# Layer 2 messages: linear map in column blocks of 64, 64 and 128, MLP turned two tiles at once, narrow gathered rows

**Profile.** How to read it: one execution, slowest core, us unless ns; L and a number is a source line. 1 busy time by engine, 2 the same in 40 slices (tenths; PEclk the granted TensorE clock), 3 DMA queues, 4 the chain that set the end, 5 groups by cost and what they waited for, 6 DMA issues and landing times. The chain is left out here.

```text
span 11077.2 us, 193953 instructions
## 1 busy us (share of the span) xinstructions
PE 6723.7 (61%) x42486; PEld 4380.7 (40%) x42486; DVE 6737.7 (61%) x20836; ACT 3130.7 (28%) x10411; POOL 5879.5 (53%) x5392
## 2 busy tenths in 40 slices
PE   5666663666662377878787881122556666666664
PEld 2433432444442167777777770000222222222222
DVE  3566663455553378888888882444326666666664
ACT  1000001100000034444444440000115555555553
POOL 2666663466663056666656660000308888888883
PEclk6777776566665589999999995555557777777776
DMA  2444444233335433333333331344337878787886
GB/s 63 122 122 122 122 125 126 75 103 103 104 103 96 41 96 103 103 102 103 104 102 103 104 102 40 113 131 131 40 114 141 144 143 144 142 144 142 144 143 155
DMA packets 1104345, 1234.73 MB, mean 111 GB/s; under 512 B 336129, under 2 KB 914012, under 8 KB 1103910
## 3 DMA queue, kind: packets, MB, share of 16 engines
q0 software_dynamic: 341248, 698.20, 31.1%
q1 hardware_dynamic: 561638, 430.32, 13.9%
q10 hardware_dynamic: 201408, 105.67, 3.5%
HBM read 769.58 MB, written 467.24 MB: 112 GB/s over the span
## 5 line engine op out<-in xcount | busy, mean ns | idle before, releaser
L947 PE MATMUL psum<-L3e_prod,L3e_S 128*128 128x480 f32 x1616 | 1166.7, 842 | 931.3 <-ACT L3e_msg L909 886.7
L793 POOL DMA_INDIRECT agg<-L3e_msg,L3e_idx x808 | 1310.1, 1621 | 246.3 <-issue 215.2
L1252 POOL DMA_INDIRECT msg_Gs<-table_s,msg_mi x808 | 802.7, 993 | 1170.6 <-DMA msg_y<-direction 985.2
L547 POOL DMA_INDIRECT L0u_G<-table_short,L0u_mi x912 | 902.2, 989 | 705.2 <-ACT L0u_mi L630 373.0
L547 POOL DMA_INDIRECT L1u_G<-table_short,L1u_mi x912 | 872.5, 957 | 590.9 <-issue 260.7
L1512 PE MATMUL psum<-msg_wl,msg_RT 128*128 128x256 f32 (+2 forms) x4848 | 1137.4, 371 | 1.3 <-ACT msg_RT L1418 1.2
L784 POOL DMA_INDIRECT L3e_G<-table,L3e_mi x808 | 805.7, 997 | 519.9 <-DVE L3e_mi L815 271.3
L1253 POOL DMA_INDIRECT msg_Gd<-table_d,msg_mi x808 | 866.7, 1073 | 273.6 <-issue 273.6
L947 PEld LDWEIGHTS psum<-L3e_prod,L3e_S 128*128 128x128 f32 x1616 | 388.2, 273 | 1418.0 <-issue 1212.8
L1512 PEld LDWEIGHTS psum<-msg_wl,msg_RT 128*128 128x128 f32 (+1 forms) x4848 | 911.6, 197 | 71.0 <-ACT msg_RT L1418 12.6
L909 ACT ACTIVATE L3e_msg<-psum 128x480 f32<-128x480 f32 x808 | 457.5, 566 | 1131.6 <-DMA agg<-L3e_msg,L3e_idx 1111.3
(11 more groups left out here) (423 smaller groups left out, 16608.8 us busy)
## 6 DMA issues: line engine op xcount, KB each, us to landing
partial<-L0u_acc SPq DMA_DIRECT2D x228, 320.0 KB, 2.3
values<-msg_U ACTq DMA_DIRECT2D x202, 320.0 KB
L3e_row<-in_src_row SPq DMA_DIRECT2D x202, 256.0 KB
partial_count<-L1u_acc SPq DMA_DIRECT2D x228, 226.0 KB, 2.3
att_V<-values ACTq DMA_DIRECT2D x456, 80.0 KB, 1.9
att_V<-values SPq DMA_DIRECT2D x456, 80.0 KB, 1.9
L0u_at<-in_tile SPq DMA_DIRECT2D x912, 32.0 KB
msg_at<-in_attr SPq DMA_DIRECT2D x202, 130.0 KB
```

What stands on the lines that cost most here:

```text
L547: pool.indirect_dma_start(G[m][:, j, :], None, table, bass.IndirectOffsetOnAxis(mi[m][:, j:j + 1], 0)).then_inc(gathered[m], 16)
L793: pool.indirect_dma_start(agg[t], bass.IndirectOffsetOnAxis(idx[b][:, t:t + 1], 0), msg[t][:, :], None, compute_op=ALU.add).then_inc(added ...
L947: nc.tensor.matmul(AGG[t % 2][:, 0:msg_w], Sk[b][:, t, :], prod[t][:, :], start=True, stop=True).then_inc(s["agg_ready"], 1)
L1252: pool.indirect_dma_start(Gs[b][:, t, :], None, table_s, bass.IndirectOffsetOnAxis(mi[b][:, t:t + 1], 0)).then_inc(gathered[b], 16)
```

**Old kernel.**

| what | before |
|---|---|
| median of 3 runs | 11,082.73 us |
| profiled execution | 11,078.93 us |
| its span | 11,077.2 us |
| TensorE matmul busy over the span | 6723.7 us (61%) |
| VectorE busy over the span | 6737.7 us (61%) |
| GpSimd busy over the span | 5879.5 us (53%) |
| ScalarE busy over the span | 3130.7 us (28%) |

**Computes.**

```python
ms = src_s[edge_src] + dst_s[edge_dst]            # 64 scalars
mv = src_v[edge_src] + dst_v[edge_dst]            # 32 vectors of 3
h = silu(_ln(edge_scalars @ rw1 + rb1, rg1, rbe1))
h = silu(_ln(h @ rw2 + rb2, rg2, rbe2))
w = h @ rw3 + roff                                # 224 weights
w1, w2, w3, w4, w5 = split(w, [64, 128, 160, 192])
o0a = w1 * ms
o0b = w4 * (einsum('eud,ed->eu', mv, Y1) / SQ3)
o1a = (w2 * ms)[:, :, None] * Y1[:, None, :]
o1b = w3[:, :, None] * mv
o1c = w5[:, :, None] * (cross(mv, Y1[:, None, :]) / SQ2)
ls = concatenate([o0a, o0b]) @ lin_ws + lin_bs    # 96 -> 128: 64 for alpha, 64 values
lv = einsum('nud,uk->nkd', concatenate([o1a, o1b, o1c]), lin_wv)   # 128 -> 32 vectors
alpha = ls[:, :64]                                # -> scores, then softmax by edge_dst
```

**Patch.** Six things change in L2's message stage.

1. The linear map used three matmuls of 256, 224 and 224 columns (704 in all) that added up in one bank. Now the products stand in `R` so that each chunk of 128 rows feeds columns of its own: 64, 64 and 128 (256 in all), each matmul with `start=True, stop=True`.
2. MLP layers are turned two tiles at once: a transpose of 128 x 128 in place of two of 128 x 64. Even tiles land on partitions 0 to 63, odd ones on 64 to 127, so there are second copies of the weights with the bias row first, and `hidden` is two activations of 64 x 256 in place of one of 64 x 512.
3. The tables and gathered rows have 160 columns in place of 224. The two multiplications of the cross product that read a shifted slice are each split into one of 128 and one of 256 elements.
4. Cross product and dot product are written behind `m` (no `dc`), and the two vector products of a tile, of 96 columns each, are one of 192.
5. The values are kept component-major in `U` (192 columns); a further copy of 64 columns goes to `VV`, and the last addition writes the vectors into `VV` with stride 3.
6. `node_pre` of L2 computes 320 columns in place of 448.

```diff
-        Gs = [sb(f"Gs{b}", [P, TG, WIDE]) for b in range(2)]
-        Gd = [sb(f"Gd{b}", [P, TG, WIDE]) for b in range(2)]
-        m = [sb(f"m{b}", [P, TG, WIDE]) for b in range(2)]
-        dc = [sb(f"dc{b}", [P, TG, 4 * NV]) for b in range(2)]
+        Gs = [sb(f"Gs{b}", [P, TG, FEAT]) for b in range(2)]
+        Gd = [sb(f"Gd{b}", [P, TG, FEAT]) for b in range(2)]
+        m = [sb(f"m{b}", [P, TG, FEAT + 4 * NV]) for b in range(2)]
-        parts = [(P, 0, 256), (P, 32, 256), (R_ - 2 * P + 1, 32, 256)]
+        parts = [(P, 0, 64), (P, 64, 128), (R_ - 2 * P + 1, 128, 256)]
...
# geometry (VectorE)
-                    done = c.mark(nc.vector.tensor_tensor(m[b][:, :, :], Gs[b][:, :, :], Gd[b][:, :, :], ALU.add))
+                    done = c.mark(nc.vector.tensor_tensor(m[b][:, :, 0:FEAT], Gs[b][:, :, :], Gd[b][:, :, :], ALU.add))
-                    turned_v = c.mark(nc.vector.tensor_tensor(three(t2[:, :, :]), three(v[:, :, 2 * NV:5 * NV]), yb(1), ALU.mult))
+                    nc.vector.tensor_tensor(two(t2[:, :, 0:NV]), two(v[:, :, 2 * NV:3 * NV]), y2(1, 1), ALU.mult)
+                    turned_v = c.mark(nc.vector.tensor_tensor(two(t2[:, :, NV:3 * NV]), two(v[:, :, 0:2 * NV]), y2(2), ALU.mult))
-                    done = c.mark(nc.vector.tensor_tensor(three(t1[:, :, :]), three(v[:, :, NV:4 * NV]), yb(2), ALU.mult))
+                    nc.vector.tensor_tensor(two(t1[:, :, 0:2 * NV]), two(v[:, :, NV:3 * NV]), y2(2), ALU.mult)
+                    done = c.mark(nc.vector.tensor_tensor(two(t1[:, :, 2 * NV:3 * NV]), two(v[:, :, 0:NV]), y2(1, 1), ALU.mult))
# product (VectorE)
-                    nc.vector.tensor_tensor(R[q][:, 160:256].rearrange("p (k c) -> p k c", c=NV), w[:, 160:192].unsqueeze(1).to_broadcast([P, 3, NV]),
-                                            dc[b][:, t, NV:4 * NV].rearrange("p (k c) -> p k c", c=NV), ALU.mult)
-                    yield
-                    nc.vector.tensor_tensor(R[q][:, 256:352].rearrange("p (k c) -> p k c", c=NV), w[:, 192:224].unsqueeze(1).to_broadcast([P, 3, NV]),
-                                            m[b][:, t, NS:FEAT].rearrange("p (k c) -> p k c", c=NV), ALU.mult).then_inc(s["r_ready"], 1)
+                    nc.vector.tensor_tensor(R[q][:, 0:192].rearrange("p (k m c) -> p m k c", m=2, c=NV), w[:, 160:224].rearrange("p (m c) -> p m c", c=NV).unsqueeze(2).to_broadcast([P, 2, 3, NV]),
+                                            m[b][:, t, NS:FEAT + 3 * NV].rearrange("p (m k c) -> p m k c", m=2, c=NV), ALU.mult).then_inc(s["r_ready"], 1)
# finish (VectorE)
-                    nc.vector.tensor_tensor(U[b][:, :, 160:256], U[b][:, :, 160:256], t3[:, :, :], ALU.add).then_inc(s["v_ready"], 1)
+                    nc.vector.tensor_tensor(VV[b][:, :, NS:FEAT].rearrange("p t (c k) -> p t k c", k=3), three(U[b][:, :, 0:96]), three(t3[:, :, :]), ALU.add).then_inc(s["v_ready"], 1)
# hidden and results (ScalarE)
-                    nc.scalar.activation(hT[n + n * b][0:H, :], TB[0:H, :], ACT.Silu, scale=gb[:, 2 * n:2 * n + 1], bias=gb[:, 2 * n + 1:2 * n + 2]).then_inc(s["hid_done"], 1)
+                    for r in range(2):
+                        rows = slice(r * H, (r + 1) * H)
+                        ins = nc.scalar.activation(hT[n + n * b][r][rows, :], TB[rows, 0:GE // 2], ACT.Silu, scale=gb[rows, 2 * n:2 * n + 1], bias=gb[rows, 2 * n + 1:2 * n + 2])
+                    ins.then_inc(s["hid_done"], 1)
-                    nc.scalar.activation(th[b][:, t, :], UB[q][:, 32:96], ACT.Tanh, scale=0.5)
-                    nc.scalar.activation(U[b][:, t, :], UB[q][:, 0:256], ACT.Copy).then_inc(s["u_copied"], 1)
+                    nc.scalar.activation(th[b][:, t, :], UB[q][:, 128:192], ACT.Tanh, scale=0.5)
+                    nc.scalar.activation(VV[b][:, t, 0:NS], UB[q][:, 192:256], ACT.Copy)
+                    nc.scalar.activation(U[b][:, t, :], UB[q][:, 0:192], ACT.Copy).then_inc(s["u_copied"], 1)
# turn and linear (TensorE)
-                    for t in range(TG):
-                        ins = nc.tensor.transpose(TB[0:H, t * P:(t + 1) * P], xn[:, (1 - n) * TG + t, :], T["ident"][:, :])
+                    for t in range(0, TG, 2):
+                        slots = xn[:, (1 - n) * TG + t:(1 - n) * TG + t + 2, :].rearrange("p t h -> p (t h)")
+                        ins = nc.tensor.transpose(TB[:, t // 2 * P:(t // 2 + 1) * P], slots, T["ident"][:, :])
-                        ins = nc.tensor.matmul(UB[q][:, lo:hi], RT[q][0:n, k * P:(k + 1) * P], wl[0:n, k, lo:hi], start=(k == 0), stop=(k == 2))
+                        ins = nc.tensor.matmul(UB[q][:, lo:hi], RT[q][0:n, k * P:(k + 1) * P], wl[0:n, k, 0:hi - lo], start=True, stop=True)
```

More of the change, by code:

```diff
@@ L1155, in message_phase @@
         stored = [s["stored0"], s["stored1"]]
[L1156 to L1159, removed]
+        w1 = sb("w1", [H + 1, H])
+        w2, w3 = [sb("w2a", [H + 1, H]), sb("w2b", [P, H])], [sb("w3a", [H + 1, 224]), sb("w3b", [P, 224])]
+        wm = sb("wm", [P, 3])
+        gb = sb("gb", [P, 4])
+        wl = sb("wl", [P, 3, P])
         ls = sb("ls", [P, 3])
@@ L1172, in message_phase @@
         rstd, rad, tmp = sb("rstd", [P, 2 * TG]), sb("rad", [P, 2 * TG]), sb("tmp", [P, 2 * TG])
-        hT = [sb(f"hT{q}", [H + 1, GE]) for q in range(3)]
+        hT = [[sb(f"hT{q}a", [H + 1, GE // 2]), sb(f"hT{q}b", [P, GE // 2])] for q in range(3)]
         t1, t2, t3 = sb("t1", [P, TG, 3 * NV]), sb("t2", [P, TG, 3 * NV]), sb("t3", [P, TG, 3 * NV])
@@ L1177, in message_phase @@
         th = [sb(f"th{b}", [P, TG, H]) for b in range(2)]
-        U = [sb(f"U{b}", [P, TG, 256]) for b in range(2)]
+        U = [sb(f"U{b}", [P, TG, 192]) for b in range(2)]
+        VV = [sb(f"V{b}", [P, TG, FEAT]) for b in range(2)]
         sm = sb("sm", [P, TG, H])
@@ L1183, in message_phase @@
         UB = [T["bank"][6], T["bank"][7]]
-        loads = 9
-        parts = [(P, 0, 256), (P, 32, 256), (R_ - 2 * P + 1, 32, 256)]
+        loads = 12
+        parts = [(P, 0, 64), (P, 64, 128), (R_ - 2 * P + 1, 128, 256)]
         per = 2 * (13 + 7 + 5)
@@ L1223, in load_scalars @@
                     sp.dma_start(at[b][:, :], D["attr64"][:, bass.ds((i * 2 + b) * GE, GE)]).then_inc(at_loaded[b], 16)
-                for dst, src in ((w1, D["L2_rw1"]), (w2, D["L2_rw2"]), (w3, D["L2_rw3"]), (gb, D["L2_gb"]), (ls, D["L2_lin_scale"])):
+                for dst, src in ((w1, D["L2_rw1"]), (w2[0], D["L2_rw2"]), (w2[1], D["L2_rw2b"]), (w3[0], D["L2_rw3"]), (w3[1], D["L2_rw3b"]), (ls, D["L2_lin_scale"])):
                     sp.dma_start(dst[:, :], src).then_inc(s["w_loaded"], 16)
+                for h in range(2):
+                    sp.dma_start(gb[h * H:(h + 1) * H, :], D["L2_gb"]).then_inc(s["w_loaded"], 16)
                 for q in range(3):
@@ L1257, in _ @@
                 dve.wait_ge(s["w_loaded"], 16 * loads)
-                for n, w in enumerate((w1, w2)):
-                    nc.vector.reduce_sum(wm[:, n:n + 1], w[:, :], AX.X).then_inc(s["centred"], 1)
-                dve.wait_ge(s["centred"], 2)
+                nc.vector.memset(wm[:, :], 0.0).then_inc(s["centred"], 1)
+                dve.wait_ge(s["centred"], 1)
+                for n, w in enumerate((w1, w2[0], w2[1])):
+                    nc.vector.reduce_sum(wm[0:w.shape[0], n:n + 1], w[:, :], AX.X).then_inc(s["centred"], 1)
+                dve.wait_ge(s["centred"], 4)
                 nc.vector.tensor_scalar(wm[:, :], wm[:, :], 1.0 / H, None, ALU.mult).then_inc(s["centred"], 1)
-                dve.wait_ge(s["centred"], 3)
-                for n, w in enumerate((w1, w2)):
-                    nc.vector.tensor_scalar(w[:, :], w[:, :], wm[:, n:n + 1], None, ALU.subtract).then_inc(s["centred"], 1)
+                dve.wait_ge(s["centred"], 5)
+                for n, w in enumerate((w1, w2[0], w2[1])):
+                    nc.vector.tensor_scalar(w[:, :], w[:, :], wm[0:w.shape[0], n:n + 1], None, ALU.subtract).then_inc(s["centred"], 1)
                 for q in range(3):
@@ L1269, in _ @@
                 for q in range(3):
-                    nc.vector.memset(hT[q][H:H + 1, :], 1.0).then_inc(s["ones_ready"], 1)
+                    nc.vector.memset(hT[q][0][H:H + 1, :], 1.0).then_inc(s["ones_ready"], 1)
+                    nc.vector.memset(hT[q][1][0:H, :], 1.0).then_inc(s["ones_ready"], 1)
                 for q in range(2):
@@ L1295, in geometry, with two, y2 @@
                         dve.wait_ge(s["r_ready"], products)
-                    done = c.mark(nc.vector.tensor_tensor(m[b][:, :, :], Gs[b][:, :, :], Gd[b][:, :, :], ALU.add))
-                    v = m[b][:, :, NS:WIDE]
+                    done = c.mark(nc.vector.tensor_tensor(m[b][:, :, 0:FEAT], Gs[b][:, :, :], Gd[b][:, :, :], ALU.add))
+                    v = m[b][:, :, NS:FEAT]
+                    def two(x):
+                        return x.rearrange("p t (k c) -> p t k c", c=NV)
+                    def y2(k, n=2):
```

(71 more changed lines are left out.)

**Outcome.** The kernel now needs 4.5% more time.

The kernel takes 11,587.84 us in place of 11,082.84 us: a ratio of 1.0453 with a 95% interval of 1.0437 to 1.047, 505 us slower. Both are medians of four runs. The whole of it lies in the message stage.

The account below looks back on a forecast made before the run. VectorE was taken to nearly bound the message stage; saving 0.67 and 0.3 us brings a group from 13.72 to 12.75 us at best, 12.9 expected. 202 times 0.82 us is 166 us, giving 10,915 us, range 10,850 to 11,020.

Parts of the forecast that it names:

- a linear map would go from 1.35 to 0.8 us: On TensorE in L2's message stage: six matmuls of 64 columns replace 704 columns, saving 0.55 us four times a group.
- TensorE would lose 2.8 us of work a group: In L2's message stage, narrower linear maps and halved turns take away 2.8 us a group, 2.25 us in the ring.
- half of 0.60 was forecast: On TensorE in the message stage: two turns of 0.6 us a group are each halved.
- VectorE's wait for ScalarE's square would vanish: In the message stage's ring, VectorE waits 0.67 us a group for the square; at best all of it is saved.
- the ring: Message-stage order: VectorE's norm, TensorE's turn, transposes, linear map, weights and layer, ScalarE's square, next norm; VectorE nearly bounds.
- The strongest way to the other side: TensorE's gap before xn grows beyond 2.3 us, its clock falls: group 13.9 us, kernel 11,120 us; chance of slower 0.05.
- ScalarE's additions would lie little in the ring: In the message stage, an extra copy per tile and second Silu per layer add 0.9 us a group, little in the ring.
- shorter turns would save 0.6 us a group: On TensorE in the message stage: two turns of 0.6 us a group are halved by turning two tiles at once.
- VectorE would save 0.3 us a group: In the message stage: shorter sum of Gs and Gd (1080 to about 815 ns), fewer products, less the split multiplications' cost.
- The products of a tile: On VectorE in the message stage: four products become three, saving 0.05 us a tile.
- The two split multiplications: On VectorE in the message stage: splitting two multiplications of the cross product adds 0.15 us.

**Why the prediction was wrong.**

The main cause of the measured outcome is TensorE's granted clock. In the message stage it fell from 0.97 to 0.54 of full speed, and a group of four tiles went from 13.72 to 16.29 us, 517 us over the stage. Inside one run of the kernel after, the 11 groups that spent only 3.0 to 3.3 us at the low level (1.2 GHz) took 13.33 us on average, and the 126 that lay wholly at it 16.49 us. With the linear map alone put back to 704 columns, the clock was 0.96 and the kernel took 11,141.6 us, 446 of the 505 us given back.

- **What TensorE's work costs was taken at the clock of before.** The forecast said that a linear map would go from 1.35 to 0.8 us, and that TensorE would lose 2.8 us of work a group. At the high level the new linear map took 0.83 us and a turn of two tiles 0.41 us, where half of 0.60 was forecast. So 2.5 us were taken away, not far off, but for a clock that was mostly not granted. At the low level the same map took 1.49 us, and TensorE was busy 14.7 us a group in place of 11.0. This is the step that failed. The page "TensorE: Matmul & The Clock Gate" of the Trainium skill, section "What's actually happening", says of the clock that "the default state is throttled, and activity releases the throttle". The traces agree in that columns added to the kernel after brought the clock from 0.54 to 0.79; busy time as the profile shows it did not, as TensorE was busy 98% of the time at 0.53. With nothing added, the three kernels with the narrow map were granted 0.54 to 0.70, the three with the wide one 0.96 to 0.99.
- **VectorE's wait for ScalarE's square would vanish, worth up to 0.67 us a group.** The stage is a ring: the norm on VectorE, TensorE's work, the square on ScalarE, the next norm. The wait grew to 3.5 us, since TensorE's part of the ring became the long one.
- **The strongest way to the other side was named, but with the wrong trigger and too small a price.** The forecast had the clock fall because TensorE's gap, in which it waits for VectorE's norm (the tile xn), would grow, and gave 13.9 us a group. The gap shrank, from 2.3 to 1.1 us a group, and the clock fell all the same; with the linear map put back the gap was 2.4 us and the clock 0.96. Six added matmuls of 16 columns in that gap left the clock at 0.53 and made the kernel 134 us slower still (11,721.6 us). Six of 224 columns in the same place brought it to 0.79 and 11,364.4 us. So the clock went with the columns that were taken away or added, and not with the mean size of the gap; 16.29 us came out in place of 13.9. A part of the gap in setting off single falls isn't ruled out: with the linear map narrowed alone the longest gap from 5000 to 6000 us was 3.1 us in place of 2.5, and a fall is seen behind one. But the kernel before also lost the clock at its gap, and had it back within the group, where the narrowed one could stay low for whole groups (44 of 201, 16.70 us each).
- **ScalarE's additions would lie little in the ring, and shorter turns would save 0.6 us a group.** With the linear map wide, the turns of two tiles saved nothing and cost 90 us (11,141.6 against 11,051.3 us), 0.40 us a group. Their Silu is two activations of 0.56 us in a row in place of one of 0.77, and TensorE waited for ScalarE's copy behind them, for less than 0.3 us a group. The clock was also lower, 0.96 against 0.99. In groups with no stretch at the low level the turns cost 0.16 us (13.81 against 13.65). How the rest divides is not shown.
- **VectorE would save 0.3 us a group.** It did, 11.82 to 11.54 us busy, but by terms that missed both ways, which is luck. The products of a tile went from 957 to 813 ns, 0.58 us a group where 0.2 was forecast. The two split multiplications cost 0.30 us in place of 0.15, and the last addition, which now writes with stride 3, went from 559 to 685 ns and stood in no term. And the saving is not what set the end. With the linear map and the turns as before and all the rest of the change kept, the kernel took 11,051.3 us, 31.5 less than before. A group fell by only 0.03 us there, about 5 us in all; the stage's sums began 16 us earlier (3879.6 against 3895.7 us), behind a node stage that computes 320 columns in place of 448, though no run took that part alone. So VectorE's saving hardly reached the group. Whether it lay beside the ring, or the added copy on ScalarE took it back, was not tested.
- **The parts do not add up.** Narrowing the linear map cost 208 us with turns of one tile and 446 us with turns of two. On the kernel before, without any other part and with the sums over the three chunks left out, it cost 133 us (one run) with a mean clock of 0.70. A sum of parts, each sized at the clock of before, could not give that.

What stays open is how the turns of two tiles pull the clock from 0.69 to 0.54 once the linear map is narrow. They give TensorE half as many transposes, and they also make it wait for ScalarE. No run tells the two apart.

**What to carry to other kernels.**

Where TensorE holds its high clock, a change that removes columns from it can cost the clock, and then all that it still does takes longer. Before counting the saving, work out the ring at both levels: here the narrowed map took 1.49 us at the low level, more than the wide one had at the high. Weight loads don't shrink with the moving columns, and they too take longer at the low clock (320 ns in place of 198). And one operation split into two on an engine in the ring delays what is queued behind it, even where that engine is idle half the time: the copy behind the Silus began 1.16 us after the first one in place of 0.68, with ScalarE busy 496 of 1000 us.

**What the runs showed of the hardware.**

TensorE was busy without a break from 5017 to 5023 us at a granted clock of 0.50, and 98% busy over 1000 us at 0.53 with six matmuls of 16 columns added to each group: a busy engine in the profile was no sign of a high clock. The reverse was seen too: with the linear map narrowed alone, the clock stayed at 1.00 through a stretch of 2 us in which TensorE did nothing, and only later fell to 0.50.
